# Expert lookup: two weighted sums behind their own products, eight rows summed on TensorE, and the cross-attention's finish reordered

## The chip, the cores and the metric

One core of a Trainium2 chip runs the whole kernel in one launch. The metric is the device time of one execution in microseconds (us), the median of several runs. The engines are named as in the profile: PE is TensorE (PEld its weight loads), DVE is VectorE, ACT is ScalarE, POOL is GpSimd and SP is SyncE, which issues most DMAs.

## The reference, cut to what matters

The model has twelve layers over `x` of shape (2, 128, 256): two batches of 128 tokens. The change lies in the ninth, an expert lookup (L2F), and in the tenth, a cross-attention with linear features (L3X). In the lookup every token has 8 heads, and every head picks 8 of 2048 experts:

```
de = down_embed[indices]                      # indices: (2, 128, 8 heads, 8 picks)
ue = up_embed[indices]
z = jnp.einsum('btd,bthkd->bthk', h, de)
z = act(z * jax.nn.softmax(sc, axis=-1))      # act = silu
out = jnp.einsum('bthk,bthkd->btd', z, ue)    # x = x + out
```

In the cross-attention the context side (`kv`, `k_sum`) doesn't depend on `x`. The query side does:

```
q_prime = relu(einsum('bhnd,fd->bhnf', heads(layernorm(x), Wq, bq), Wqf))
out = einsum('bhmf,bhfe->bhme', q_prime, kv) / (einsum('bhmf,bhf->bhm', q_prime, k_sum)[..., None] + 1e-8)
x = x + merge(out) @ Wo.T + bo
```

## The kernel before

Tokens lie on the 128 partitions. `layer_L2F` writes one program for each engine, and each engine runs its program in that order, with semaphores between engines. Nothing is scheduled by a planner: the order of the code is the order on the engine.

**The lookup's end.** The work is cut into 16 chunks, one for each batch and head (chunk 8 and later are batch 1). A chunk's 8 expert rows (128 numbers of `down_embed`, then 256 of `up_embed`) are gathered for all tokens by 8 indirect DMAs on POOL (line 2415) into one of four slots of `rows`; a slot is free again when the weighted sum of the chunk that had it is done (semaphore `s_used`). The last chunk is gathered as two pieces of 4 rows, so there are 17 pieces, numbered 0 to 16; pieces 15 and 16 are the halves of the last chunk. For a piece DVE does two things:

- `products(m)`: the 8 rows times `h` (L2636), a sum over 128 (L2637), times the softmax weight (L2638), which gives `z`.
- `weighted_sum(m)`: ACT has made exp(-z) (L2507, `exp_z`); DVE adds 1, inverts and multiplies (L2646, L2647, L2649), which gives 8 weights for each token; then for each row `x = row * weight + x` (L2651), 8 instructions that each need the one before.

The loop at the end of the DVE program runs `products(m)` and then `weighted_sum(m - 1)`, so that ACT's exp of a piece lies behind the sums of the piece before it.

**The cross-attention** runs its context side on PE and ACT under the lookup. When `x` of a batch is complete, DVE takes its moments (`moments3`, L2662), POOL the inverse root, DVE the norm (`norm3`), and `finish(b, n)` runs in steps n = 0 to 6 on PE: 0 turns the normed `x` (L2180), 1 makes the queries (L2330), 2 and 3 the two halves of the features (L2339), 4 the read of the summary (L2346, bank `bank_kv[b]`), 5 turns the result (L2352), 6 multiplies by Wo (L2357). ACT copies between the steps: the queries in two halves (L2494), the features with a ReLU (L2498), the turned result (L2502). DVE divides (`divided`, L2689 to L2693) and adds the output to `x` (`add_out`, L2701). `finish(0, ...)` up to step 4 lies earlier, under the lookup. Batch 1 has to wait for the last weighted sum. `idle_products` (L270) are matmuls of the identity whose result nobody reads.

## Time and profile before

| what | value |
|---|---|
| time, median of 3 runs | 1156.78 us (1155.86 to 1159.64) |
| the profiled execution's own time | 1157.84 us |
| its span, first to last instruction | 1156.0 us |
| DVE busy | 684.7 us (59%) |
| PE busy | 1047.1 us (91%) |
| POOL busy | 171.1 us (15%) |
| mean granted TensorE clock | 0.97 of full speed |

Times inside the trace count from the start of the span. The part that the change touches lies between about 942 us (the last chunks of the lookup) and about 1001 us (the start of the next layer), some 5% of the span; shares over the whole span say little about it, so it is read from the timeline of that stretch.

### The profile page before, as it was taken

Reading aid. Unit: us, or ns where it says so; the run is one execution under the profiler, and the core shown is the slowest. Engines: PE = TensorE matmul, PEld = TensorE weight load, DVE = VectorE, ACT = ScalarE, POOL = GpSimd, SP = SyncE. Lnnn points to the kernel's source line nnn. Section 1 sums busy time; section 2 is a strip of 40 time slices with the busy share of each in tenths; the row PEclk is TensorE's granted clock in tenths of the full one; section 3 lists DMA queues with packets and bytes.
Section 4 is the critical chain, followed back from the end, with each engine's and each line's share of the span. In section 5 each row is a group of like instructions: output and inputs, shape, how many; then the busy total and the mean of one; then the engine's idle time right before and its main releaser. Section 6 shows DMA issues by size and latency. Waiting matters only on the chain.

```text
span 1156.0 us, 23042 instructions
## 1 busy us (share of the span) xinstructions
PE 1047.1 (91%) x9407; PEld 724.5 (63%) x9407; DVE 684.7 (59%) x1514; ACT 484.8 (42%) x1093; POOL 171.1 (15%) x178
## 2 busy tenths in 40 slices
PE   7989899998998899999999998898999980877998
PEld 6866566655886455555555665677666660756776
DVE  4544367765326867765566652646668987475332
ACT  2112156674323235555555676443445440132332
POOL 0003400000000000000000000002777775000000
PEclk9999989999999989999999999999999995898999
DMA  9311300001202100000000000202556554005661
GB/s 352 125 67 43 141 2 2 2 2 73 115 1 93 81 1 2 2 2 1 2 1 2 2 3 2 88 1 85 151 149 193 148 146 117 16 23 209 225 228 55
DMA packets 17015, 85.37 MB, mean 74 GB/s; under 512 B 3216, under 2 KB 4240, under 8 KB 13200
## 3 DMA queue, kind: packets, MB, share of 16 engines
q1 hardware_dynamic: 8720, 58.74, 13.3%
q0 software_dynamic: 8192, 25.17, 7.7%
q8 instruction: 75, 1.23, 0.4%
q14 instruction: 28, 0.23, 0.1%
HBM read 83.64 MB, written 0.26 MB: 73 GB/s over the span
## 4 chain that ended last, share of the span: by engine, by line
PE 68%; DVE 15%; POOL 8%; issue 5%; ACT 2%; DMA 1%; POOLq 0%; SPq 0%; DVEq 0%; ACTq 0%
PE L2X_bank_ring L1708 8%; PE L2X_bank_ring L1724 7%; POOL L2F_rows L2415 6%; PE L2X_bank_read L1738 6%; PE L1X_banks_scores L941 3%; DVE x L2651 3%; PE L2X_bank_ring L3760 3%; PE L3F_bank_y L3432 3%; PE L1X_bank_proj L3710 2%; PE L1A_bank_qk L1192 2%; PE L0X_bank_moments L475 2%; PE L0X_bank_k L464 2%; PE L3F_bank_gate_up L3392 2%; PE L1X_bank_read L957 2%; PE L2X_bank_ring L3775 2%
## 5 line engine op out<-in xcount | busy, mean ns | idle before, releaser
L1980 DVE TENSOR_REDUCE L2X_max_parts<-L2X_bank_ring 128x1 f32<-128x512 f32 x256 | 158.1, 683 | 83.8 <-PE L2X_bank_ring L1708 83.8
L1891 ACT ACTIVATE L2X_context_exp<-L2X_bank_ring 128x384 f32<-128x384 f32 (+1 forms) x384 | 144.0, 462 | 70.0 <-PE L2X_bank_ring L1724 67.3
L2415 POOL DMA_INDIRECT L2F_rows<-in_L2F_embed_dram,L2F_expert x128 | 133.0, 1039 | 56.2 <-issue 37.7
L1041 ACT ACTIVATE L1X_probs<-L1X_clipped,L1X_drop,L1X_keep 128x1024 f32<-128x1024 f32 x64 | 78.4, 1239 | 41.6 <-DVE L1X_clipped L1092 29.5
L1092 DVE TENSOR_SCALAR L1X_clipped<-L1X_banks_scores 128x1024 f32<-128x1024 f32 x64 | 75.4, 1219 | 33.6 <-PE L1X_banks_scores L941 30.7
L1738 PEld LDWEIGHTS L2X_bank_read<-L2X_context_exp,L2X_context_v_ones 128*32 128x32 f32 x2048 | 50.2, 109 | 44.4 <-issue 34.1
L1738 PE MATMUL L2X_bank_read<-L2X_context_exp,L2X_context_v_ones 128*32 128x128 f32 x2048 | 75.9, 277 | 1.1 <-ACT L2X_context_exp L1891 0.8
L2651 DVE SCALAR_TENSOR_TENSOR x<-L2F_rows,L2F_expert_weight,x 128x256 f32<-128x256 f32 x128 | 62.6, 489 | 4.6
L222 POOL TENSOR_TENSOR L2A_ln_var_inv_sqrt<-L2A_ln_var_plus_eps,consts 128x2 f32<-128x2 f32 x1 | 0.7, 697 | 349.2 <-DVE L2A_ln_var_plus_eps L217 349.2
L2518 ACT ACTIVATE L3X_k_features<-L2F_banks_pair 128x1024 f32<-128x1024 f32 x32 | 32.8, 1024 | 41.9 <-PE L2F_banks_pair L2286 41.9
L1708 PE MATMUL L2X_bank_ring<-L1X_kT,L2X_q_masked 32*128 32x512 f32 x224 | 47.1, 661 | 1.1 <-DVE L2X_q_masked L2007 1.1
L941 PE MATMUL L1X_banks_scores<-L1X_q_blocks,L1X_kT 32*128 32x256 f32 x512 | 38.5, 417 | 7.6 <-issue 3.4
L1724 PE MATMUL L2X_bank_ring<-L2X_q_and_max,L1X_kT 32*128 32x256 f32 (+1 forms) x384 | 41.5, 473 | 0.0
L957 PE MATMUL L1X_bank_read<-L1X_probs,L1X_v_ones 128*32 128x128 f32 x1024 | 39.8, 278 | 1.4 <-ACT L1X_probs L1041 1.4
L3568 DVE SCALAR_TENSOR_TENSOR L3F_silu<-L3F_tanh,L3F_bank_gate_up 128x192 f32<-128x192 f32 x17 | 6.0, 353 | 57.4 <-ACT L3F_tanh L3492 57.4
L957 PEld LDWEIGHTS L1X_bank_read<-L1X_probs,L1X_v_ones 128*32 128x32 f32 x1024 | 24.5, 109 | 24.0 <-issue 21.4
L2286 PE MATMUL L2F_banks_pair<-slot,L3X_kT 64*128 64x256 f32 x256 | 36.3, 402 | 0.8 <-ACT L3X_kT L2477 0.8
L464 PE MATMUL L0X_bank_k<-slot,ctxT 128*128 128x256 f32 x128 | 32.2, 397 | 5.2 <-DMA ctxT<-in_ctxT_dram 5.2
L2299 PE MATMUL L2F_bank_sim<-slot,ctxT 128*128 128x256 f32 x128 | 36.2, 405 | 0.0
L2636 DVE TENSOR_TENSOR L2F_rows<-L2F_rows,L2F_h 128x1024 f32<-128x1024 f32 (+1 forms) x17 | 19.8, 1162 | 27.5 <-DMA L2F_rows<-in_L2F_embed_dram,L2F_expert 27.2
L2310 PEld LDWEIGHTS L2F_bank_sim<-L3X_k_features,L3X_v_ones 128*34 128x34 f32 x512 | 25.8, 111 | 15.8 <-issue 15.8
L270 PE MATMUL L2F_bank_sim<-consts 128*128 128x128 f32 x52 | 8.1, 323 | 30.2 <-DVE L2F_z L2638 30.2
(672 smaller groups left out, 2130.0 us busy)
## 6 DMA issues: line engine op xcount, KB each, us to landing
L3F_expert_weights<-in_L3F_experts_dram SPq DMA_DIRECT2D x16, 1280.0 KB, 5.6
L0X_tokens<-in_L0X_tokens_dram SPq DMA_DIRECT2D x8, 512.0 KB, 15.1
ctxT<-in_ctxT_dram SPq DMA_DIRECT2D x7, 512.0 KB, 13.5
slot<-in_L1A_dram SPq DMA_DIRECT2D x1, 3584.0 KB, 11.7
slot<-in_L0F_dram SPq DMA_DIRECT2D x1, 3072.0 KB, 11.1
slot<-in_L1A_groups_dram SPq DMA_DIRECT2D x2, 1536.0 KB, 7.9
slot<-in_L2A_dram SPq DMA_DIRECT2D x1, 3072.0 KB, 11.3
slot<-in_L2F_dram SPq DMA_DIRECT2D x1, 2476.5 KB, 9.3
```

Of the source, the lines that this page charges most:

```text
L464: m = nc.tensor.matmul(bank_k[i % 3][:, u * D:(u + 1) * D], env.ctx(k, b, 2 * t + u), wk[:, k, :], start=(k == 0), stop=(k == KC - 1))
L941: i = nc.tensor.matmul(pair_s[(2 * n + r // 2) % NPAIR][:, at:at + 2 * P], kT[b][lo:lo + 32, c, t * P:(t + 1) * P], rhs, start=True, stop= ...
L957: i = nc.tensor.matmul(bank_o[32 * j:32 * j + 32, col:col + P], vop[:, t, h * VW:h * VW + 32], pr[:, u % NP, at:at + P], start=(t == 0 and ...
L1041: nc.scalar.activation(pr[:, u % NP, :], sc[:, u % NP, :], ACT.Exp, bias=drop[:, n:n + 1], scale=keep[:, n:n + 1]).then_inc(s_p, 1)
L1092: nc.vector.tensor_scalar(sc[:, u % NP, :], pair_s[u % NPAIR][:, :], CLIP, -CLIP, ALU.min, ALU.max).then_inc(s_cl, 1)
L1708: nc.tensor.matmul(bank[:, :], qm[32 * g:32 * g + 32, b, c, j, :], cT[s % SETS][32 * g:32 * g + 32, blk * 512:(blk + 1) * 512], start=True ...
L1724: nc.tensor.matmul(bank[:, 0:width(s)], cT[s % SETS][32 * g:32 * g + 32, t * P:(t + 1) * P], qx[32 * g:32 * g + 32, s % 2, 0:width(s)], st ...
L1738: i = nc.tensor.matmul(bank_o[32 * g:32 * g + 32, j * P:(j + 1) * P], cvp[:, t, h * VW:h * VW + 32], ex[:, n % NE, g, j * P:(j + 1) * P], ...
L1891: nc.scalar.activation(ex[:, n % NE, g, 0:width(s)], bank_of(s_e, done(n) + g + 1)[:, 0:width(s)], ACT.Exp, scale=SCALE).then_inc(s_e, 1)
L1980: nc.vector.tensor_reduce(parts[:, j, g, blk:blk + 1], bank_of(s_ft, n)[:, :], AX, ALU.max).then_inc(s_ft, 1)
L2415: pool.indirect_dma_start(out=rows[:, r, k, :], out_offset=None, in_=env.dram["L2F_embed"], in_offset=bass.IndirectOffsetOnAxis(idx[:, b, ...
L2651: i = nc.vector.scalar_tensor_tensor(out=env.x[:, b, :], in0=rows[:, r, k, P:EMB], scalar=wt[:, m % 3, k:k + 1], in1=env.x[:, b, :], op0=A ...
```

## The change

Four edits, all in `layer_L2F`:

1. From piece 12 on, DVE runs the weighted sum of a piece right behind its own products: `weighted_sum(12)` goes ahead of `products(13)`, then `weighted_sum(13)` and `weighted_sum(14)` stand behind `products(13)` and `products(14)`. The two halves of the last chunk have both products first, then both sets of weights, then both sums.
2. Eight of the last 16 rows are not summed by DVE: rows 4 to 7 of chunk 14 and rows 2, 3, 6, 7 of chunk 15. ACT makes a diagonal matrix of each row's weights (identity times weight, 128x128), PE multiplies the diagonal by the row (128x256) and adds all eight into one bank (`mix`), and DVE adds that bank to `x` at the end, behind a wait for it.
3. The 18 idle products ahead of the finish of batch 1 become 3 ahead of the last four `mix` matmuls and 8 behind them.
4. In the finish: ACT signals each half of the queries by itself, and step 2 waits for the first half alone; step 4 waits for the halves of the features one by one; step 6 of batch 0 moves behind step 4 of batch 1, and 4 idle products behind it go; on DVE `add_out(0)` moves behind `divided(1)`.

```diff
+    BY_PRODUCT = {last - 1: (4, 5, 6, 7), last: (2, 3), last + 1: (6, 7)}
...
@@ PE
-                pe.wait_ge(s_q3c, b + 1)
+                pe.wait_ge(s_q3c, KC * b + half + 1)
...
-                pe.wait_ge(s_qfc, 2 * (b + 1))
                 for j in range(NPAIR):
+                    if j % 4 == 0:
+                        pe.wait_ge(s_qfc, 2 * b + j // 4 + 1)
...
+        def mix(m):
+            r = ring[pieces[m][0]]
+            for q, (n, k) in enumerate(by_product):
+                if n == m:
+                    pe.wait_ge(s_diag, q + 1)
+                    i = nc.tensor.matmul(bank_mix[:, 0:D], diagonal[:, q, :], rows[:, r, k, P:EMB], start=(q == 0),
+                                         stop=(q == len(by_product) - 1))
+            if m == last + 1:
+                i.then_inc(s_mix, 1)
...
+        mix(last - 1)
         pe.wait_ge(s_z, len(pieces))
-        idle_products(M, bank_v, 18)
+        idle_products(M, bank_v, 3)
+        mix(last)
+        mix(last + 1)
+        idle_products(M, bank_v, 8)
         finish(1, 0, bank_k, bank_k, None, bank_k)
...
         finish(1, 3, None, None, (bank_p0, bank_p1), None)
+        finish(1, 4, None, None, None, None)
         finish(0, 6, None, None, None, bank_kv[0])
-        finish(1, 4, None, None, None, None)
-        idle_products(M, bank_v, 4)
         finish(1, 5, bank_k, None, None, None)
...
@@ ACT
+        def diagonals(m):
+            act.wait_ge(s_wt, m - last + 2)
+            if m == last - 1:
+                act.wait_ge(s_used, m - 1)
+            for q, (n, k) in enumerate(by_product):
+                if n == m:
+                    nc.scalar.activation(diagonal[:, q, :], env.const("ident"), ACT.Copy,
+                                         scale=wt[:, m % 3, k:k + 1]).then_inc(s_diag, 1)
...
-        for m in range(len(exp_step), len(pieces)):
+        for m in range(len(exp_step), last):
             exp_z(m)
+        diagonals(last - 1)
+        exp_z(last)
+        exp_z(last + 1)
+        diagonals(last)
+        diagonals(last + 1)
...
@@ DVE
-        for m in range(len(pieces) + 1):
+        for m in range(len(pieces)):
...
-            if m < len(pieces):
-                products(m)
-            if m:
+            if m == DIRECT:
+                weighted_sum(m - 1)
+            products(m)
+            if DIRECT <= m < last:
+                weighted_sum(m)
+            elif m and m < last:
                 weighted_sum(m - 1)
...
+        weights(last)
+        weights(last + 1)
+        sums(last)
+        sums(last + 1)
+        dve.wait_ge(s_mix, 1)
+        chain3(nc.vector.tensor_tensor(env.x[:, 1, :], env.x[:, 1, :], bank_mix[:, 0:D], ALU.add))
         moments3(1)
         norm3(1)
         divided(0)
         kv_blocks(1)
+        divided(1)
         add_out(0, bank_kv[0])
-        divided(1)
         add_out(1, bank_k)
```

`DIRECT` is 13 and `last` is 15. `weights(m)` is the first half of the old `weighted_sum` (it signals ACT for the pieces in `BY_PRODUCT`), `sums(m)` the second half without the rows that PE takes.

**DVE, the pieces 12 to 14.** The first row is the sums of piece 11; the rows `L2F_rows<-L2F_rows,L2F_h`, `L2F_z<-L2F_rows` and `L2F_z<-L2F_z,L2F_softmax` are the products of a piece, the three after them the weights. Before:

```order
L2651 SCALAR_TENSOR_TENSOR x<-L2F_rows,L2F_expert_weight,x 128x256 x8
L2636 TENSOR_TENSOR L2F_rows<-L2F_rows,L2F_h 128x8x128
L2637 TENSOR_REDUCE L2F_z<-L2F_rows 128x8
L2638 TENSOR_TENSOR L2F_z<-L2F_z,L2F_softmax 128x8
L2646 TENSOR_SCALAR L2F_z_exp<-L2F_z_exp 128x8
L2647 RECIPROCAL L2F_z_exp<-L2F_z_exp 128x8
L2649 TENSOR_TENSOR L2F_expert_weight<-L2F_z,L2F_z_exp 128x8
L2651 SCALAR_TENSOR_TENSOR x<-L2F_rows,L2F_expert_weight,x 128x256 x8
L2636 TENSOR_TENSOR L2F_rows<-L2F_rows,L2F_h 128x8x128
```

The same place on DVE with the change, from the sums of piece 11 to the products of piece 14:

```order
L2692 SCALAR_TENSOR_TENSOR x<-L2F_rows,L2F_expert_weight,x 128x256 x8
L2676 TENSOR_SCALAR L2F_z_exp<-L2F_z_exp 128x8
L2677 RECIPROCAL L2F_z_exp<-L2F_z_exp 128x8
L2679 TENSOR_TENSOR L2F_expert_weight<-L2F_z,L2F_z_exp 128x8
L2692 SCALAR_TENSOR_TENSOR x<-L2F_rows,L2F_expert_weight,x 128x256 x8
L2669 TENSOR_TENSOR L2F_rows<-L2F_rows,L2F_h 128x8x128
L2670 TENSOR_REDUCE L2F_z<-L2F_rows 128x8
L2671 TENSOR_TENSOR L2F_z<-L2F_z,L2F_softmax 128x8
L2676 TENSOR_SCALAR L2F_z_exp<-L2F_z_exp 128x8
L2677 RECIPROCAL L2F_z_exp<-L2F_z_exp 128x8
L2679 TENSOR_TENSOR L2F_expert_weight<-L2F_z,L2F_z_exp 128x8
L2692 SCALAR_TENSOR_TENSOR x<-L2F_rows,L2F_expert_weight,x 128x256 x8
```

The weights and sums of piece 12 now stand ahead of the products of piece 13, and those of piece 13 ahead of the products of piece 14.

**DVE, the end of the lookup**, from the products of the last half-chunk (piece 16) to the moments of batch 1. Before:

```order
L2636 TENSOR_TENSOR L2F_rows<-L2F_rows,L2F_h 128x4x128
L2637 TENSOR_REDUCE L2F_z<-L2F_rows 128x4
L2638 TENSOR_TENSOR L2F_z<-L2F_z,L2F_softmax 128x4
L2646 TENSOR_SCALAR L2F_z_exp<-L2F_z_exp 128x4
L2647 RECIPROCAL L2F_z_exp<-L2F_z_exp 128x4
L2649 TENSOR_TENSOR L2F_expert_weight<-L2F_z,L2F_z_exp 128x4
L2651 SCALAR_TENSOR_TENSOR x<-L2F_rows,L2F_expert_weight,x 128x256 x4
L2646 TENSOR_SCALAR L2F_z_exp<-L2F_z_exp 128x4
L2647 RECIPROCAL L2F_z_exp<-L2F_z_exp 128x4
L2649 TENSOR_TENSOR L2F_expert_weight<-L2F_z,L2F_z_exp 128x4
L2651 SCALAR_TENSOR_TENSOR x<-L2F_rows,L2F_expert_weight,x 128x256 x4
L2662 BN_STATS L2F_ln_stats<-x 128x6
```

The same place on DVE with the change (the bank in `L2F_banks_pair` is the one that PE's eight products are added into):

```order
L2669 TENSOR_TENSOR L2F_rows<-L2F_rows,L2F_h 128x4x128
L2670 TENSOR_REDUCE L2F_z<-L2F_rows 128x4
L2671 TENSOR_TENSOR L2F_z<-L2F_z,L2F_softmax 128x4
L2676 TENSOR_SCALAR L2F_z_exp<-L2F_z_exp 128x4
L2677 RECIPROCAL L2F_z_exp<-L2F_z_exp 128x4
L2679 TENSOR_TENSOR L2F_expert_weight<-L2F_z,L2F_z_exp 128x4
L2676 TENSOR_SCALAR L2F_z_exp<-L2F_z_exp 128x4
L2677 RECIPROCAL L2F_z_exp<-L2F_z_exp 128x4
L2679 TENSOR_TENSOR L2F_expert_weight<-L2F_z,L2F_z_exp 128x4
L2692 SCALAR_TENSOR_TENSOR x<-L2F_rows,L2F_expert_weight,x 128x256 x4
L2782 TENSOR_TENSOR x<-x,L2F_banks_pair 128x256
L2707 BN_STATS L2F_ln_stats<-x 128x6
```

Eight additions of a row to `x` behind the last products became four, and one addition of the bank came in, behind a wait for PE.

**PE, the finish of batch 1**, from its features (`L2F_banks_pair<-L2F_pair_scores,slot`) on; `L2F_bank_sim` is `bank_kv` of either batch or the idle bank. Before:

```order
L2339 MATMUL L2F_banks_pair<-L2F_pair_scores,slot 128x128 x8
L2357 MATMUL L2F_bank_sim<-slot,L3X_yT 128x256 x2
L2346 MATMUL L2F_bank_sim<-L2F_pair_scores,L2F_sim 128x34 x8
L270 MATMUL L2F_bank_sim<-consts 128x128 x4
L2352 MATMUL L2F_bank_keys<-consts,L2F_pair_scores 128x128 x2
L270 MATMUL L2F_bank_sim<-consts 128x128 x4
L2357 MATMUL L2F_bank_keys<-slot,L3X_yT 128x256 x2
```

The same place on PE with the change:

```order
L2344 MATMUL L2F_banks_pair<-L2F_pair_scores,slot 128x128 x8
L2352 MATMUL L2F_bank_sim<-L2F_pair_scores,L2F_sim 128x34 x8
L2363 MATMUL L2F_bank_sim<-slot,L3X_yT 128x256 x2
L2358 MATMUL L2F_bank_keys<-consts,L2F_pair_scores 128x128 x2
L270 MATMUL L2F_bank_sim<-consts 128x128 x4
L2363 MATMUL L2F_bank_keys<-slot,L3X_yT 128x256 x2
```

The output product of batch 0 stands behind the read of batch 1, no longer ahead of it, and the first four idle products are gone.

## Rows read from the trace of the kernel before

**Rows 1.** The page: shares of the chain that ended last, by engine.

```profile
PE 68%; DVE 15%; POOL 8%; issue 5%; ACT 2%; DMA 1%; POOLq 0%; SPq 0%; DVEq 0%; ACTq 0%
```

**Rows 2.** Chain of waits, 920 to 1012 us: start, duration, engine, tile, line.

```profile
963.35 2.99 DMA L2F_rows<-in_L2F_embed_dram,L2F_expert
...
1000.00 0.43 DVE x L2701
```

**Rows 3.** Timeline of DVE: start, duration, what; in brackets the idle time before.

```profile
949.68 4.18 DVE L2651 SCALAR_TENSOR_TENSOR x<-L2F_rows,L2F_expert_weight,x 128x256 f32<-128x256 f32 x8
955.84 1.23 DVE L2636 TENSOR_TENSOR L2F_rows<-L2F_rows,L2F_h 128x1024 f32<-128x1024 f32 x1 [1.97 <-DMA L2F_rows<-in_L2F_embed_dram,L2F_expert]
...
966.44 1.23 DVE L2636 TENSOR_TENSOR L2F_rows<-L2F_rows,L2F_h 128x1024 f32<-128x1024 f32 x1 [3.18 <-DMA L2F_rows<-in_L2F_embed_dram,L2F_expert]
...
968.95 0.17 DVE L2638 TENSOR_TENSOR L2F_z<-L2F_z,L2F_softmax 128x8 f32<-128x8 f32 x1
969.04 0.17 DVE L2646 TENSOR_SCALAR L2F_z_exp<-L2F_z_exp 128x8 f32<-128x8 f32 x1
...
969.67 4.18 DVE L2651 SCALAR_TENSOR_TENSOR x<-L2F_rows,L2F_expert_weight,x 128x256 f32<-128x256 f32 x8
973.89 0.69 DVE L2636 TENSOR_TENSOR L2F_rows<-L2F_rows,L2F_h 128x512 f32<-128x512 f32 x1
...
975.42 0.17 DVE L2646 TENSOR_SCALAR L2F_z_exp<-L2F_z_exp 128x8 f32<-128x8 f32 x1
...
985.05 2.05 DVE L2651 SCALAR_TENSOR_TENSOR x<-L2F_rows,L2F_expert_weight,x 128x256 f32<-128x256 f32 x4
987.13 0.43 DVE L2662 BATCH_NORM_STATS2 L2F_ln_stats<-x 128x6 f32<-128x256 f32 x1
```

**Rows 4.** Timeline of POOL, the gathers of the last two chunks.

```profile
956.49 1.40 POOL L2415 DMA_INDIRECT L2F_rows<-in_L2F_embed_dram,L2F_expert  x1 [0.30 <-issue]
...
960.72 0.95 POOL L2415 DMA_INDIRECT L2F_rows<-in_L2F_embed_dram,L2F_expert  x1 [0.30 <-issue]
...
968.80 0.96 POOL L2415 DMA_INDIRECT L2F_rows<-in_L2F_embed_dram,L2F_expert  x1 [0.31 <-issue]
...
973.95 1.46 POOL L2415 DMA_INDIRECT L2F_rows<-in_L2F_embed_dram,L2F_expert  x1 [0.30 <-issue]
```

**Rows 5.** Tile `L2F_rows` on POOL, 973 to 976 us: the last two gathers, issue to landing.

```profile
DMA to landing us min/median/max: 3.1/3.4/3.6
```

**Rows 6.** Timeline of ACT: the exp of piece 14, the queries of batch 1.

```profile
969.15 0.21 ACT L2507 ACTIVATE L2F_z_exp<-L2F_z 128x8 f32<-128x8 f32 x1 [10.39 <-DVE L2F_z L2638]
...
991.23 0.63 ACT L2494 ACTIVATE L2F_pair_scores<-L2F_bank_keys,slot 128x128 f32<-128x128 f32 x2 [1.25 <-PE L2F_bank_keys L2330]
```

**Rows 7.** Timeline of PE; one matmul of this type stands as two instructions.

```profile
981.88 5.91 PE L270 MATMUL L2F_bank_sim<-consts 128*128 128x128 f32 x36 [30.15 <-DVE L2F_z L2638]
...
991.91 2.05 PE L2339 MATMUL L2F_banks_pair<-L2F_pair_scores,slot 128*128 128x128 f32 x16 [0.50 <-ACT L2F_pair_scores L2494]
993.80 1.03 PE L2357 MATMUL L2F_bank_sim<-slot,L3X_yT 128*128 128x256 f32 x4
994.74 1.94 PE L2346 MATMUL L2F_bank_sim<-L2F_pair_scores,L2F_sim 128*128 128x34 f32 x16
...
1005.26 3.27 PE L3120 MATMUL L3A_bank_scores<-L3A_xT,slot 128*128 128x256 f32 x8 [0.69 <-ACT L3A_xT L262]
```

**Rows 8.** Windows of PE: length, busy (instructions), granted clock, DMA share, GB/s.

```profile
954.00:955.00 1.00, 0.00 (x0) 0.80 0.54 134
...
984.00:985.00 1.00, 1.00 (x6) 0.50 0.00 0
985.00:986.00 1.00, 1.00 (x10) 0.84 0.00 0
...
1006.00:1007.00 1.00, 1.00 (x3) 0.50 0.00 0
```

**Rows 9.** Timeline of SP's queue in the last layer (L3F).

```profile
1037.33 3.83 SPq L3361 DMA_DIRECT2D L3F_expert_weights<-in_L3F_experts_dram  x4
```

More of the change, by code:

```diff
@@ L2493, in finish @@
                 for c in range(KC):
-                    i = nc.scalar.activation(qT3[:, c, :], bank_q[:, D + c * P:D + (c + 1) * P], ACT.Identity, bias=w3("bq")[:, c:c + 1])
-                i.then_inc(s_q3c, 1)
+                    nc.scalar.activation(qT3[:, c, :], bank_q[:, D + c * P:D + (c + 1) * P], ACT.Identity,
+                                         bias=w3("bq")[:, c:c + 1]).then_inc(s_q3c, 1)
             if n in (2, 3):
@@ L2638, in products, with weights @@
             nc.vector.tensor_tensor(zz[:, m % 3, lo:hi], zz[:, m % 3, lo:hi], soft[:, b, h, lo:hi], ALU.mult).then_inc(s_z, 1)
-        def weighted_sum(m):
+        def weights(m):
             n, lo, hi = pieces[m]
-            b, h = chunks[n]
-            r = ring[n]
             dve.wait_ge(s_ze, m + 1)
@@ L2648, in weighted_sum, with sums @@
             dve.wait_ge(s_z, m + 1)
-            chain(nc.vector.tensor_tensor(wt[:, m % 3, lo:hi], zz[:, m % 3, lo:hi], ze[:, m % 3, lo:hi], ALU.mult))
-            for k in range(lo, hi):
+            i = nc.vector.tensor_tensor(wt[:, m % 3, lo:hi], zz[:, m % 3, lo:hi], ze[:, m % 3, lo:hi], ALU.mult)
+            if m in BY_PRODUCT:
+                i.then_inc(s_wt, 1)
+                dve.wait_ge(s_wt, m - last + 2)
+            else:
+                chain(i)
+        def sums(m):
+            n, lo, hi = pieces[m]
+            b, h = chunks[n]
+            r = ring[n]
+            ks = [k for k in range(lo, hi) if k not in BY_PRODUCT.get(m, ())]
+            for k in ks:
                 i = nc.vector.scalar_tensor_tensor(out=env.x[:, b, :], in0=rows[:, r, k, P:EMB], scalar=wt[:, m % 3, k:k + 1],
                                                    in1=env.x[:, b, :], op0=ALU.mult, op1=ALU.add)
-                if k < hi - 1:
+                if k != ks[-1]:
                     chain(i)
@@ L2656, in weighted_sum @@
             dve.wait_ge(s_used, m + 1)
+        def weighted_sum(m):
+            weights(m)
+            sums(m)
         chain3 = Chain(dve, s_chain3)
```

8 lines of the change are left out of this document (6 added, 2 removed).

## The prediction

> **What bounds the kernel now.** I read the page first, for how the chain that ended last is spread [rows 1]: mostly PE, but 15% of it DVE and 8% POOL, so some stages have another limit than PE. The chain of waits from 920 us on shows which: POOL's gathers lead to the landing of chunk 14's last rows, asked for at 963.35 us [rows 2]; from there DVE is on the chain to the moments of batch 1 at 987.13 us [rows 3], and the finish of the cross-attention then runs to the last addition to `x` at 1000.00 us [rows 2]. The timeline of DVE says more: it sits idle 1.97 us ahead of the products of piece 13 and 3.18 us ahead of those of piece 14, waiting for gathers, and from 966.44 us on works without a break to 987.13 us [rows 3]. So up to 966.4 us the gathers set the pace, and behind it 20.7 us of DVE work. POOL issues its last gather at 973.95 us [rows 4]; it lands 3.1 to 3.6 us later [rows 5], at 977.05 to 977.55 us. DVE came to those rows only at 980.2 us (the sums of piece 14 start their weights at 975.42 and take 4.8 us) [rows 3]. DVE is thus about 2.7 us behind the data, and has the weights and sums of pieces 15 and 16 still to do.
>
> PE does nothing in this stretch: it waits 30.15 us, and its 36 idle instructions start at 981.88 us [rows 7]. Its clock fell while it sat idle (0.80 granted in the microsecond from 954 us, on the way from 2.4 to 1.2 GHz) was still low in the microsecond from 984 us, with PE at work since 981.88, and came back within the next [rows 7, 8].
>
> What follows waits for `x`: the largest later load, the weights of the last layer, is issued at 1037.33 us, a layer further on [rows 9]. A gain before 1000 us should arrive at the end whole, except for the clock's luck (below).
>
> **The change, part by part.** Durations are those of [rows 3] where no other group is named. A weighted sum of eight takes 4.85 us (969.04 to 973.89), products of eight 2.60 us to the next instruction and 2.68 to the end of `z` (966.44 to 968.95 + 0.17), products of four 1.53 us (973.89 to 975.42), one set of weights 0.63 us (969.04 to 969.67), one addition of a row 0.52 us (2.08 for four, 985.05 to 987.13).
>
> *The reordering.* `weighted_sum(12)` starts where the sums of piece 11 end, at 953.89 us (949.68 + 4.18 and a gap), in time that was idle or that held products which can wait. It ends at 958.74. The products of piece 13 follow, `z` at 961.42. Now the sums want ACT's exp of this very `z`. The exp of piece 14 started 0.03 us after its `z` and took 0.21 us [rows 6]; with 0.04 us back, the weights start at 961.70, which costs 0.36 us against the old order. The sums of piece 13 end at 966.55. Piece 14 could start at 966.44, so it starts 0.1 us late: 4.85 us of sums went into 5.15 us of idle time. Its `z` is there at 969.23, the weights start at 969.51, and only four rows are left to DVE: 972.22. The products of piece 15 need rows asked for at 968.80 us [rows 4], landed by 972.4 us; they end at 974.0. Then DVE waits for the last gather. I take its landing at 977.5 us, the later end, since products run beside the last gathers in either order. Products of piece 16: `z` at 979.1 us. Two sets of weights, 980.3; four rows, 982.4 us.
>
> *The eight rows on PE.* Behind the last `z` PE does 3 idle products (6 instructions, 1.0 us at 5.91 us for 36 [rows 7]): 980.1. The diagonals of piece 15 wait for its weights (979.7 us). No row shows such an activation; the nearest, two copies of 128x128 with a bias, took 0.63 us [rows 6], so they are ready at 980.3 and those of piece 16 at 981.0. Even at twice that ACT keeps ahead of PE's last matmuls at the low clock. The four diagonals of piece 14 are made from 970.2 us on, about 1.3 us of ACT ahead of an exp that is wanted at 974.0: hidden. Their matmuls too, under DVE's wait.
> The four late matmuls are eight instructions of 128x256. Eight such took 3.27 us at the low clock (1005.26 us, granted 0.50) [rows 7, 8]; four took 1.03 us at the full one [rows 7], so eight some 1.9. From 980.3 us on that is 983.5 or 982.2 us. DVE's addition of the bank (0.43 us [rows 2]) is queued ahead of the moments and with them of everything, and waits for the later of PE and its own sums (982.4): the moments start at 984.0 or 982.9 us, a gain of 3.1 to 4.2 us on 987.13. PE takes up work at 979.1 us after an idle stretch, as it did at 981.88, and was then at the low clock for over three microseconds [rows 7, 8]; the four matmuls would end little later than that. I take 3.3 us, near the low end.
>
> *The clock behind it.* PE is then busy without a gap from 979.1 us to about 985, and the finish starts about 986, with the clock back. The smaller number of idle products costs nothing as long as this holds.
>
> *The finish.* Step 2 of batch 1 started at 991.91 us, behind both query copies (0.63 us for the pair from 991.23); waiting for the first alone saves about 0.27 us [rows 6, 7]. Step 6 of batch 0 lay between the features and the read, 993.80 to 994.74, 0.94 us [rows 7]; behind the read it is covered by DVE's division. The second ReLU is then the next thing that could hold the read, at its fifth of eight products; the read's first half (about 0.95 of its 1.94 us) covers it to within 0.1 us. Together 1.1 to 1.25 us; I take 1.2. `add_out(0)` behind `divided(1)` lies under PE's last steps.
>
> Queues: POOL issues the same gathers in the same order and SP nothing new. Sum: 3.3 + 1.2 = 4.5 us. Against the profiled execution's own time, 1157.84 us, that is 1153.3; this execution was 1.06 us over the median of 1156.78, so the median to expect is 1152.3 us.
>
> *A rule against it.* The last gather becomes the bound, so whatever slows POOL now counts. A gather beside the products took 1.40 us (956.49) and 1.46 us (973.95), one beside the row additions 0.95 us (960.72), the same as one with nothing beside it [rows 3, 4]. The change leaves about as many products beside gathers and puts four more row additions there, so by the rows the landing stays. The Trainium skill (SBUF — State Buffer, Who interferes with whom) says that a VectorE instruction with two SBUF inputs contends with a GpSimd instruction that reads SBUF. That fits the products; but the row additions have two SBUF inputs as well, and there the trace doesn't show it. By the rule the sum would be that of the second rival below, 1154.3 us.
>
> **The rivals.**
> - *The clock is back for the late matmuls.* PE has done the first four of them from about 970 us on; if that brings the clock up and it stays up, the moments start at 982.9: gain 4.2 + 1.2, 1151.4 us. Against it: PE's last work before had ended at 951.7 us (981.88 less 30.15), and in the microsecond from 954 the clock was falling already [rows 7, 8]; between the first four and the last four PE sits idle some 5 us again.
> - *The gathers stretch.* If each of four row additions (0.5 us) held a gather for its whole length, the landing and all behind it would be 2 us later: gain 2.5 us, 1154.3. The 0.95 us at 960.72 speaks against it [rows 4].
> - *The next layers' clock.* At 1006 us the clock is low too [rows 8], though PE had worked shortly before. Shifting PE's work may take this stretch away or lengthen it: eight instructions take 3.27 us instead of 1.9, so 1.4 us per such piece either way. Upward: 1153.7 to 1155.
> - *The gain was hidden anyway.* If POOL's end moves with DVE, only the finish's 1.2 us remain: 1155.6.
> - *Slower.* If the clock drops between the last idle product and the finish or within it, PE's steps of the finish run at the low clock. Those in [rows 7], 2.05 + 1.94 + 1.03 = 5.0 us, would double: +0.5 us on balance, 1157.3. With the turns and the queries, at most all 12.9 us from the moments to the end of `x`, it is 1165.2 at the worst. It decides from 4.5 us of loss on. Against it: in the old order PE also ran out of idle products before the finish (at 987.79 us, 0.66 us behind the start of the moments), and the finish ran at the full clock, four instructions in 1.03 us [rows 3, 7].
>
> **How the numbers follow.** A change within 0.3% (3.5 us) is about what this measurement can't tell from none; it reaches down to 1153.3. Chances: forecast 0.55 (its own range 1151.6 to 1153.4), clock back early 0.13, gathers stretch 0.09, next layers' clock 0.13, hidden 0.05, slower 0.05. Faster: nine tenths of the first, the second whole, a third of the fourth, 0.67; slower 0.05; the rest, 0.28, the same. For eight in ten: from 1149.8 us (early clock, and 1.4 us back in the next layer) to 1155.2 (the gathers or the next layer's clock).
>
> **What would show it.** Right: no idle time of DVE ahead of piece 14, a wait of 3 to 4 us ahead of piece 16, the moments of batch 1 between 982.9 and 984.2 us, PE as the last releaser of the bank's addition, and from the moments to the end of `x` 11.7 us instead of 12.9. Wrong: gathers of over 1 us beside row additions, a landing after 978.5 us, a low granted clock behind 986 us, or DVE's own sums ending behind PE.

## The result, and the profile after

The changed kernel takes 1153.51 us (median of 11 runs, 1150.76 to 1157.11), the kernel before in the same rounds 1156.78 (11 runs, 1155.31 to 1160.58): a ratio of 0.9964, 95% interval 0.995 to 0.9977, which is 4.2 us less (2.7 to 5.8). The medians alone lie 3.3 us apart. The forecast was 1152.3, a ratio of 0.9961. The time came out near the forecast. The stage did not: its first term was mis-sized, and the traces show where.

The profiled execution took 1155.48 us, with a span of 1153.9 us (before: 1157.84 and 1156.0). On the page the chain that ended last has less DVE and more POOL than in [rows 1]:

```profile
PE 69%; DVE 11%; POOL 10%; issue 5%; ACT 2%; DMA 2%; POOLq 0%; SPq 0%; DVEq 0%; ACTq 0%
```

The timeline of DVE answers to [rows 3]: products (L2669), weights (L2676 to L2679), sums (L2692), the new addition of the bank (L2782), the moments (L2707), the last addition to `x` (L2746).

```profile
968.14 1.23 DVE L2669 TENSOR_TENSOR L2F_rows<-L2F_rows,L2F_h 128x1024 f32<-128x1024 f32 x1
...
970.66 0.17 DVE L2671 TENSOR_TENSOR L2F_z<-L2F_z,L2F_softmax 128x8 f32<-128x8 f32 x1
971.10 0.35 DVE L2676 TENSOR_SCALAR L2F_z_exp<-L2F_z_exp 128x8 f32<-128x8 f32 x1 [0.28 <-ACT L2F_z_exp L2526]
...
971.99 2.04 DVE L2692 SCALAR_TENSOR_TENSOR x<-L2F_rows,L2F_expert_weight,x 128x256 f32<-128x256 f32 x4
974.07 0.69 DVE L2669 TENSOR_TENSOR L2F_rows<-L2F_rows,L2F_h 128x512 f32<-128x512 f32 x1
...
978.98 0.69 DVE L2669 TENSOR_TENSOR L2F_rows<-L2F_rows,L2F_h 128x512 f32<-128x512 f32 x1 [3.30 <-DMA L2F_rows<-in_L2F_embed_dram,L2F_expert]
...
980.42 0.16 DVE L2671 TENSOR_TENSOR L2F_z<-L2F_z,L2F_softmax 128x4 f32<-128x4 f32 x1
...
981.72 2.05 DVE L2692 SCALAR_TENSOR_TENSOR x<-L2F_rows,L2F_expert_weight,x 128x256 f32<-128x256 f32 x4
985.81 0.42 DVE L2782 TENSOR_TENSOR x<-x,L2F_banks_pair 128x256 f32<-128x256 f32 x1 [2.04 <-PE L2F_banks_pair L2372]
986.27 0.43 DVE L2707 BATCH_NORM_STATS2 L2F_ln_stats<-x 128x6 f32<-128x256 f32 x1
...
997.98 0.42 DVE L2746 TENSOR_TENSOR x<-x,L2F_bank_keys 128x256 f32<-128x256 f32 x1 [1.91 <-PE L2F_bank_keys L2363]
```

The idle time ahead of piece 14 (3.18 us before) is gone, and DVE now waits 3.30 us for the last gather: it is no longer behind the data. But its own sums end at 983.77 us, and then it waits 2.04 us for PE. From the moments to the last addition it is 11.71 us, where it was 12.87 [rows 2, 3]. PE's timeline, against [rows 7], says what DVE waits for (L2372 is `mix`):

```profile
972.45 3.78 PE L2372 MATMUL L2F_banks_pair<-L2F_rows 128*128 128x256 f32 x8 [20.76 <-ACT L2F_rows L2568]
980.64 1.65 PE L270 MATMUL L2F_bank_sim<-consts 128*128 128x128 f32 x6 [4.41 <-DVE L2F_z L2671]
982.08 3.62 PE L2372 MATMUL L2F_banks_pair<-L2F_rows 128*128 128x256 f32 x8
985.49 2.49 PE L270 MATMUL L2F_bank_sim<-consts 128*128 128x128 f32 x16
...
990.78 2.05 PE L2344 MATMUL L2F_banks_pair<-L2F_pair_scores,slot 128*128 128x128 f32 x16 [0.24 <-ACT L2F_pair_scores L2513]
992.72 1.94 PE L2352 MATMUL L2F_bank_sim<-L2F_pair_scores,L2F_sim 128*128 128x34 f32 x16
```

The late products took 3.62 us for eight instructions, with three idle products (1.65 us) ahead of them. The windows of PE (length, busy share with instructions, granted clock, DMA share, GB/s; before: [rows 8]) show why:

```profile
975.00:976.00 1.00, 1.00 (x3) 0.50 0.37 137
976.00:977.00 1.00, 0.23 (x1) 0.81 0.60 152
978.00:979.00 1.00, 0.00 (x0) 1.00 0.30 118
979.00:980.00 1.00, 0.00 (x0) 0.89 0.00 0
980.00:981.00 1.00, 0.36 (x1) 0.50 0.00 0
...
985.00:986.00 1.00, 1.00 (x5) 0.50 0.00 0
986.00:987.00 1.00, 1.00 (x8) 0.70 0.00 0
```

The first four matmuls (972.45 us on) did bring the clock back to 2.4 GHz, but only as they ended; PE then sat idle, and the clock was back at 1.2 GHz as the last four began. It rose again when these were over. POOL's gathers beside the row additions mostly kept their 0.95 us (three took 1.06 to 1.18), those that began beside products did not [rows 4]:

```profile
956.58 1.18 POOL L2434 DMA_INDIRECT L2F_rows<-in_L2F_embed_dram,L2F_expert  x1 [0.30 <-issue]
...
960.69 1.48 POOL L2434 DMA_INDIRECT L2F_rows<-in_L2F_embed_dram,L2F_expert  x1 [0.30 <-issue]
...
974.27 1.31 POOL L2434 DMA_INDIRECT L2F_rows<-in_L2F_embed_dram,L2F_expert  x1 [0.30 <-issue]
975.89 0.95 POOL L2434 DMA_INDIRECT L2F_rows<-in_L2F_embed_dram,L2F_expert  x1 [0.30 <-issue]
```

### The profile page after: what moved, and what is told of

Its sections match the earlier page's. It is cut to its first block, busy times and chain, and to the rows that moved or that the text cites. A ratio compares the mean times of both kernels' runs of the same rounds, so it can differ in the third digit from the quotient of the medians.

```text
span 1153.9 us, 23033 instructions
## 1 busy us (share of the span) xinstructions
PE 1052.0 (91%) x9401; PEld 727.8 (63%) x9401; DVE 681.5 (59%) x1507; ACT 487.2 (42%) x1101; POOL 171.4 (15%) x178
## 3 DMA queue, kind: packets, MB, share of 16 engines
q8 instruction: 75, 1.23, 0.4%
## 4 chain that ended last, share of the span: by engine, by line
PE 69%; DVE 11%; POOL 10%; issue 5%; ACT 2%; DMA 2%; POOLq 0%; SPq 0%; DVEq 0%; ACTq 0%
POOL L2F_rows L2434 8%; PE L2X_bank_ring L1708 8%; PE L2X_bank_ring L1724 7%; PE L2X_bank_read L1738 6%; PE L1X_banks_scores L941 3%; PE L2X_bank_ring L3814 3%; PE L3F_bank_y L3486 3%; PE L1X_bank_proj L3764 2%; PE L1A_bank_qk L1192 2%; PE L0X_bank_moments L475 2%; PE L0X_bank_k L464 2%; PE L3F_bank_gate_up L3446 2%; PE L1X_bank_read L957 2%; PE L2X_bank_ring L3829 2%; PE L3F_bank_gathered L3435 2%
## 5 line engine op out<-in xcount | busy, mean ns | idle before, releaser
L2434 POOL DMA_INDIRECT L2F_rows<-in_L2F_embed_dram,L2F_expert x128 | 133.3, 1041 | 56.2 <-issue 37.7
L2692 DVE SCALAR_TENSOR_TENSOR x<-L2F_rows,L2F_expert_weight,x 128x256 f32<-128x256 f32 x120 | 58.6, 488 | 4.3
L2669 DVE TENSOR_TENSOR L2F_rows<-L2F_rows,L2F_h 128x1024 f32<-128x1024 f32 (+1 forms) x17 | 19.7, 1161 | 26.1 <-DMA L2F_rows<-in_L2F_embed_dram,L2F_expert 25.9
L2315 PE MATMUL L2F_bank_sim<-L3X_k_features,L3X_v_ones 128*34 128x128 f32 x512 | 34.0, 276 | 0.0
```

What stands on the lines that cost most here:

```text
L2315: i = nc.tensor.matmul(bank_kv[b][lo:lo + 2 * VW, at:at + P], vo[:, n % NB, j * 2 * VW:(j + 1) * 2 * VW], kf[:, n % NB, j, :, :].rearrange ...
L2434: pool.indirect_dma_start(out=rows[:, r, k, :], out_offset=None, in_=env.dram["L2F_embed"], in_offset=bass.IndirectOffsetOnAxis(idx[:, b, ...
L2692: i = nc.vector.scalar_tensor_tensor(out=env.x[:, b, :], in0=rows[:, r, k, P:EMB], scalar=wt[:, m % 3, k:k + 1], in1=env.x[:, b, :], op0=A ...
```

## How the runs are compared

Executions differ by up to 5.6 us in when the stage begins (first gather of chunk 12 at 930.65 to 936.25 us), so each profile is read in three stretches, in us: **gathers**, from the first gather of chunk 12 to the landing of the last one (the start of piece 16's products where DVE waited for them; else an estimate: the issue of the last gather plus 3.6 us, the longest of [rows 5], since that gather ran beside products and took 1.46 us; where DVE waited, it took 0.95 and landed 3.1 to 3.2 us behind its issue); **landing to moments**; **finish**, from the moments to the last addition to `x`. The gain is what the three together lost against the first row. e4, r3, s3 and s4 were executed once each. The ratio is to the kernel before on the same chip.

| kernel | gathers | landing to moments | finish | gain | ratio (95%) |
|---|---|---|---|---|---|
| before | 45.42 | 9.58 | 12.87 | | |
| before again (s4) | 45.63 | 9.59 | 12.86 | -0.2 | |
| the change | 45.97 | 7.29 | 11.71 | 2.9 | 0.9964 (0.995 to 0.9977) |
| the change again (r1) | 45.94 | 7.29 | 11.72 | 2.9 | 0.9969 (0.9952 to 0.9986) |
| e1, finish alone | 45.53 | 9.58 | 11.71 | 1.1 | 0.9988 (0.9967 to 1.001) |
| e2, no products on PE | 44.95 | 6.91 | 11.72 | 4.3 | 0.9974 (0.9956 to 0.9991) |
| e3, PE kept busy | 45.86 | 5.29 | 11.71 | 5.0 | 0.9962 (0.9945 to 0.9979) |
| e4, old order | 45.58 | 5.88 | 11.71 | 4.7 | |
| r2, old order again | 45.65 | 5.87 | 11.71 | 4.6 | 0.9964 (0.9952 to 0.9976) |
| r3, without the 3 idle | 46.37 | 6.99 | 11.80 | 2.7 | |
| r4, piece 15 ahead | 45.41 | 6.01 | 11.72 | 4.7 | 0.9945 (0.9932 to 0.9957) |
| s1, fewer idle | 46.36 | 4.65 | 11.71 | 5.2 | 0.9951 (0.9929 to 0.9973) |
| s2, no idle | 45.77 | 5.65 | 12.56 | 3.9 | 0.9962 (0.9947 to 0.9978) |
| s3, halves alone | 45.57 | 9.59 | 12.45 | 0.3 | |

The last two stretches repeat within 0.01 us between two executions of one kernel (three kernels were profiled twice); the intervals of the times are 2.8 to 5.1 us wide. So the causes are read from the last two stretches, and the times only have to agree with them. The first stretch is less steady: from its first gather to its 15th, where DVE's order is still the same in all these kernels, it took 18.9 to 19.9 us (19.2 in the kernel before), so that up to 0.7 us of a gain arises ahead of the place where DVE's order was changed.

## The experiments

**e1: the finish alone.** The kernel before with edit 4 only.

```diff
-                pe.wait_ge(s_q3c, b + 1)
+                pe.wait_ge(s_q3c, KC * b + half + 1)
...
+        finish(1, 4, None, None, None, None)
         finish(0, 6, None, None, None, bank_kv[0])
-        finish(1, 4, None, None, None, None)
-        idle_products(M, bank_v, 4)
...
```

> The kernel before with the fourth edit alone (query halves signalled apart, feature halves waited for apart, output product of batch 0 behind the read of batch 1). From the start of the products of piece 12 to the moments of batch 1 the kernel before took 40.7 us and the change 38.4; from these moments to the last addition to x 12.9 and 11.7. If the edits are independent, this kernel takes 40.7 and 11.7, and its time is 1.2 us under the kernel before. If the finish gained only because PE came to it in another state of the clock, it takes 12.9 us or something between.

The finish fell from 12.87 to 11.71 us, the stretch ahead of it stayed at 9.58. The time (1155.76 against 1158.84 us, 0.9988) can't tell 1.2 us from nothing; the trace can.

**e2: no products on PE.** The change without the eight products: DVE sums all 16 rows, PE does 18 idle products as before.

```diff
-    BY_PRODUCT = {last - 1: (4, 5, 6, 7), last: (2, 3), last + 1: (6, 7)}
+    BY_PRODUCT = {}
...
```

The lines that make, use and wait for the products go with it.

> The change without the second and third edit: DVE sums all 16 rows itself, PE does 18 idle products as before. Theory: the eight products gain nothing, since PE makes the last four at the low clock and DVE waits 2.0 us for them; the last z then lies 32.8 us behind the start of the products of piece 12 as in the change, two sets of weights take 1.2 us and eight rows 4.2, so the moments come at 38.1 us (change: 38.4). Rival: the products carry the gain and DVE's eight rows cost their full price on top: 40.2 us or more. Time: the theory says within 0.5 us of the change, the rival 2 us more.

DVE's timeline of this kernel, the products of piece 16 and the eight sums of pieces 15 and 16:

```profile
975.60 0.69 DVE L2661 TENSOR_TENSOR L2F_rows<-L2F_rows,L2F_h 128x512 f32<-128x512 f32 x1 [0.99 <-DMA L2F_rows<-in_L2F_embed_dram,L2F_expert]
...
978.35 4.13 DVE L2684 SCALAR_TENSOR_TENSOR x<-L2F_rows,L2F_expert_weight,x 128x256 f32<-128x256 f32 x8
```

With the reordering alone DVE already waits for the last gather, and the moments come 6.91 us behind the landing: 0.4 us sooner than in the change. In the change's order, with PE as it runs there, the eight products gained nothing at all; the reordering did the work.

**e3: PE kept busy.** The change with 18 more idle products behind the first four matmuls, so that PE doesn't stop ahead of the last four.

```diff
         mix(last - 1)
+        idle_products(M, bank_v, 18)
         pe.wait_ge(s_z, len(pieces))
```

> The change with 18 idle products between the first four and the last four matmuls with diagonals, so that PE has no idle stretch of 4.4 us ahead of the last ones. Theory: the last four run at the full clock (under 2 us, not 3.6), end before DVE's own four rows, and the moments come at 36.5 us behind the start of the products of piece 12 (change: 38.4), some 1.9 us sooner. Rival: the late matmuls wait for ACT's diagonals, one by one, and a faster clock changes little: 38 us or more. A second rival: the idle products overrun the last z at the low clock and the moments come later than 38.4 us.

PE's timeline, and behind it DVE's last sums and the addition of the bank:

```profile
969.99 3.78 PE L2372 MATMUL L2F_banks_pair<-L2F_rows 128*128 128x256 f32 x8 [19.84 <-ACT L2F_rows L2569]
973.56 5.59 PE L270 MATMUL L2F_bank_sim<-consts 128*128 128x128 f32 x42
979.14 1.99 PE L2372 MATMUL L2F_banks_pair<-L2F_rows 128*128 128x256 f32 x8
```

```profile
979.30 2.05 DVE L2693 SCALAR_TENSOR_TENSOR x<-L2F_rows,L2F_expert_weight,x 128x256 f32<-128x256 f32 x4
981.38 0.42 DVE L2783 TENSOR_TENSOR x<-x,L2F_banks_pair 128x256 f32<-128x256 f32 x1
```

The window of PE in which the late products run:

```profile
980.00:981.00 1.00, 1.00 (x7) 1.00 0.00 0
```

The same eight instructions take 1.99 us at the full clock instead of 3.62 at the low one, DVE's wait of 2.04 us is gone, and the moments come 5.29 us behind the landing: 2.0 us sooner than in the change, with nothing else altered. So the low clock under the late products costs the change 2.0 us of this stretch.

**e4 and r2: the old order with the products.** DVE sums each piece up to piece 14 behind the products of the next, as before; the eight products stay on PE, and the two halves of the last chunk end as in the change.

```diff
-    DIRECT = 13
+    DIRECT = 99
...
-            elif m and m < last:
+            elif m and m <= last:
```

> The change with the old order of the pieces (weighted sum of a piece behind the products of the next), the products with diagonals kept. Theory: DVE has 4.85 us of sums less to do in its idle time, reaches the products of piece 16 at 31.8 us behind the start of those of piece 12 instead of 31.2, and PE's last matmuls at the low clock end last: the moments at 39.0 us. So the reordering would be worth 0.6 us when eight rows lie on PE. Rival: the reordering carries most of the gain, and without it the moments come at 40 us or later.

> The changed kernel with VectorE's old order of products and sums up to piece 15 (each sum behind the products of the next piece), the eight products on PE kept, now in rounds. Theory (its one time, 1150.22 us, was as much luck as gain: its stage was 1.4 us shorter than the change's from landing to moments, and the landing moved by half a microsecond): median 1151.5 to 1153 us, 5.7 to 6.1 us from the landing to the moments, eight late instructions in about 2 us. Rival (the new order costs more than that, since the exp's way out and back is paid twice): 1150 to 1151 us.

The one execution of e4 gave 1150.22 us; the median of r2 is 1154.74 us, over the 1151.5 to 1153 expected, on a chip where the kernel before took 1159.08 (0.9964). That first time was luck, the stretch of 5.9 us was not. PE's timeline of r2:

```profile
978.04 3.63 PE L2372 MATMUL L2F_banks_pair<-L2F_rows 128*128 128x256 f32 x8 [24.62 <-ACT L2F_rows L2568]
981.51 0.83 PE L270 MATMUL L2F_bank_sim<-consts 128*128 128x128 f32 x6
982.25 1.99 PE L2372 MATMUL L2F_banks_pair<-L2F_rows 128*128 128x256 f32 x8
```

And a window of PE under the last four:

```profile
983.00:984.00 1.00, 1.00 (x6) 1.00 0.00 0
```

My first theory had PE at the low clock here too, and fell. In the old order the first four matmuls come later, at 978.04 us; PE goes from them through the idle products into the last four without a gap, and these run at the full clock. And DVE comes to piece 16 only about 0.6 us behind its landing, for the products have taken four rows of piece 14 off it. So the reordering and the products take off the same 2.7 us of DVE's lateness: the reordering alone leaves none of it (e2), the products alone 0.6 us (r2). Both together come out behind either alone: the moments lie 7.29 us behind the landing in the change, 6.91 in e2 and 5.87 in r2. With the products on PE the new order is a loss of 1.4 us in this stretch, since it brings the first four matmuls forward and so opens the gap of 4.41 us behind them. With that gap filled (e3, 5.29) the two together beat the products alone, by 0.6 us.

**r1: the change again**, unaltered.

> The changed kernel once more, unaltered. Theory (the late products run at the low clock because PE has stood idle since about 974 us; this belongs to the order of the work, not to one execution): PE's clock is low again under the last eight instructions of the products, these take 3.3 to 3.7 us, VectorE waits 1.9 to 2.2 us for them, and the moments of batch 1 start 7.1 to 7.4 us after the last gather has landed. Rival (the clock's fall there was chance): the eight take about 2 us and the moments come 5.3 to 5.9 us after the landing. Time 1153 to 1154 us by either.

All of it repeats: eight late instructions in 3.62 us, a wait of 2.04 us, 7.29 us from landing to moments. The clock's fall there belongs to the order of the work. The median, 1156.14 us, is over the 1153 to 1154 expected, on a chip where the kernel before took 1159.08; the ratio, 0.9969, is near that of the change.

**r3: without the three idle products.**

```diff
         pe.wait_ge(s_z, len(pieces))
-        idle_products(M, bank_v, 3)
         mix(last)
```

> The changed kernel without the three idle products between the last z and the late products on PE. Theory (these took 1.65 us at the low clock and outlasted the diagonals by some 0.6 us): the late products start 0.5 to 0.7 us sooner against the last z, still at the low clock (3.3 to 3.7 us), and the moments come 6.6 to 6.9 us after the landing instead of 7.29. Rival (the three bring the clock back sooner, so that without them the products' end stays where it was or comes later): 7.2 us or more.

6.99 us, 0.3 less than the change, where I expected 0.4 to 0.7 less. PE's late products, and its window ahead of them:

```profile
984.45 3.75 PE L2372 MATMUL L2F_banks_pair<-L2F_rows 128*128 128x256 f32 x8 [5.44 <-ACT L2F_rows L2567]
```

```profile
980.00:981.00 1.00, 0.00 (x0) 0.50 0.63 143
```

The late instructions start 1.23 us behind the start of the last `z` (983.22 to 984.45 us) instead of 1.66 (980.42 to 982.08): without the idle products they wait for ACT's diagonals. They take 3.75 us instead of 3.62. So in this one execution the three idle products delay the late ones by 0.4 us and give a third of that back. The clock stayed at 0.50 behind the first four matmuls here; the rise to 1.00 in between, as in the change, is not there every time.

**r4, s1, s2: piece 15 in the wait.** DVE has 3.3 us to wait for the last gather. Here it weighs and sums piece 15 in that time, so that only piece 16 stands behind the landing; PE gets idle products around it (r4: 4, 18 and 6; s1: 4, 10 and 4; s2: none).

```diff
         mix(last - 1)
+        idle_products(M, bank_v, 4)
+        mix(last)
+        idle_products(M, bank_v, 18)
         pe.wait_ge(s_z, len(pieces))
-        idle_products(M, bank_v, 3)
-        mix(last)
+        idle_products(M, bank_v, 6)
         mix(last + 1)
...
+        diagonals(last)
         exp_z(last + 1)
-        diagonals(last)
...
-            if DIRECT <= m < last:
+            if DIRECT <= m:
                 weighted_sum(m)
...
-        weights(last)
-        weights(last + 1)
-        sums(last)
-        sums(last + 1)
```

> The changed kernel with piece 15 finished (weights, two rows on VectorE, two as products) in the wait for the last gather, so that only piece 16 stands behind the landing, and PE kept busy with idle products in that wait (4 between the products of pieces 14 and 15, 18 behind those of piece 15, 6 behind the last z, for the 3 of the change). Worked out from the stage: products of four 1.45 us, exp's way and weights 1.34, two rows 1.03, bank 0.46: 4.3 us from the landing to the moments, against 7.29 in the change and 5.29 with PE kept busy alone. Theory (behind the landing DVE's chain and PE's clock are what counts): the moments 4.2 to 4.6 us after the landing, time 1150 to 1151.5 us. Rival (piece 15's two row additions, now beside the last gathers, hold POOL up): landing 0.5 to 1 us later, time 1151.5 to 1152.5 us.

> The kernel that finishes piece 15 alone, with 10 idle products instead of 18 behind the products of piece 15 and 4 instead of 6 behind the last z. There the 48 idle instructions took 5.52 us at the full clock and held the last four matmul instructions back to 982.18 us, 2.06 us behind VectorE's own rows. Theory (these idle products alone were too long): 28 instructions take 3.2 us, VectorE no longer waits for PE, the moments come 4.2 to 4.5 us after the last gather has landed (6.0 to 6.1 there), and the time falls by 1.3 to 1.9 us against that kernel: a ratio of 0.9925 to 0.994 to the kernel before. Rival (with less work PE's clock falls in the wait): the last four instructions take 1.6 us or more and the moments come after 5 us.

> The same kernel without any idle products between the products of piece 14 and the last ones (those behind them stay). What the low clock costs by itself: the last four instructions take 1.6 to 1.9 us instead of 1.03 and VectorE waits some 0.5 to 0.8 us for them, so the moments come 4.8 to 5.2 us after the landing; the finish still runs at the full clock (11.7 us from the moments to the end of x). Time 0.4 to 0.8 us over that of the kernel with fewer idle products. Rival (the clock is up anyway, since PE works on piece 15 shortly before): no difference in the stage.

PE's timeline behind the products of piece 15, of r4, then s1, then s2:

```profile
976.82 5.52 PE L270 MATMUL L2F_bank_sim<-consts 128*128 128x128 f32 x48
982.18 1.03 PE L2372 MATMUL L2F_banks_pair<-L2F_rows 128*128 128x256 f32 x4
```

```profile
977.92 2.39 PE L270 MATMUL L2F_bank_sim<-consts 128*128 128x128 f32 x20
980.68 1.16 PE L270 MATMUL L2F_bank_sim<-consts 128*128 128x128 f32 x8 [0.36 <-DVE L2F_z L2673]
981.96 1.13 PE L2372 MATMUL L2F_banks_pair<-L2F_rows 128*128 128x256 f32 x4
```

```profile
982.02 2.05 PE L2372 MATMUL L2F_banks_pair<-L2F_rows 128*128 128x256 f32 x4 [2.99 <-ACT L2F_rows L2567]
983.86 3.62 PE L270 MATMUL L2F_bank_sim<-consts 128*128 128x128 f32 x16
987.27 0.63 PE L2185 MATMUL L2F_bank_keys<-consts,L2F_xn 128*128 128x128 f32 x2
```

In r4 the idle products themselves were the last thing that DVE waited for: I had sized them too long by about 2 us, and the moments came after 6.01 us instead of 4.2 to 4.6. With s1 they come after 4.65 us, the best of all, a little over the 4.2 to 4.5 expected since PE's end still holds DVE for 0.69 us. In s2, with no idle products, the last four instructions take 2.05 us (expected 1.6 to 1.9), and the low clock reaches past them: the 16 idle instructions behind take 3.62 us instead of 1.95 and hold the first turn of the finish, which lengthens to 12.56 us. This I had not expected. The windows around that turn (it starts at 987.27 us):

```profile
986.00:987.00 1.00, 1.00 (x6) 0.50 0.00 0
987.00:988.00 1.00, 1.00 (x8) 0.59 0.00 0
```

So the low clock costs 1.0 us ahead of the moments and 0.85 in the finish. Both r4 (0.9945, 1151.76 us) and s1 (0.9951, 1152.35 us) beat the kernel before; against the change (0.9964) their intervals overlap, so that they are faster than it is shown by the stretches alone. Nor do the times show s1 faster than r4: its 0.9951 misses the 0.9925 to 0.994 expected, and in its profile the gathers took 0.95 us longer.

**s3: the halves alone.** The kernel before with the separate signals of the query and feature copies, step 6 of batch 0 left where it was.

```diff
-                pe.wait_ge(s_q3c, b + 1)
+                pe.wait_ge(s_q3c, KC * b + half + 1)
...
-                pe.wait_ge(s_qfc, 2 * (b + 1))
                 for j in range(NPAIR):
+                    if j % 4 == 0:
+                        pe.wait_ge(s_qfc, 2 * b + j // 4 + 1)
```

> The kernel before with the halves of the finish alone (each query copy and each feature copy signals by itself), step 6 of batch 0 left ahead of the read. Theory (the prediction's split: 0.27 us for the query halves, 0.9 us for the moved step 6): from the moments to the end of x 12.6 us, against 12.87 before and 11.71 with all of the edit. Rival (the halves carry more, for the read's first half can start sooner too): 12.3 us or less.

The finish took 12.45 us (moments at 991.41, last addition at 1003.86), between the two. The halves are worth 0.42 us: the features start 0.26 us sooner, and from there to the division it is 4.66 us instead of 4.81. Step 6, with the 4 idle products and `add_out(0)` that moved with it, is worth the other 0.74.

**s4: the kernel before again.**

> The kernel before once more, unaltered, to see what in its stage and behind it belongs to the order of the work and what to one execution. In all runs so far the moments came 9.6 us after the landing where the old order had no products, and the finish took 12.87 us; behind the end of x the twelve profiles so far run 154.1 to 156.3 us to the end of the span, and the short ones (154.1 to 154.7) all lack a stretch of about 4 us at the low clock that the kernel before and the change both show some 5 us behind the end of x. Theory (that stretch is not set by the change): the stage reads 9.5 to 9.7 and 12.8 to 12.9 us again, while the landing moves by up to 4 us and the remainder behind x lies anywhere from 154 to 156.3 us. Rival (the stretch belongs to the order of the old finish): it is there again, the remainder 155.8 to 156.2 us.

The stage reads the same to 0.02 us (9.59 and 12.86). Behind the last addition it ran 154.6 us to the end of the span, where the first execution ran 156.0. A stretch of low clock behind the stage is missing; at 1006 us it stood at 0.50 in [rows 8], and here, at the same distance from the end of `x`:

```profile
1007.00:1008.00 1.00, 1.00 (x5) 1.00 0.00 0
1008.00:1009.00 1.00, 1.00 (x6) 1.00 0.00 0
```

The eight instructions that took 3.27 us there [rows 7] took 1.99 here. Some 30 us later it is the other way round: the windows of PE from 1036 to 1042 us are at 0.50 here, those of the first execution from 1035 to 1041 at 1.00. One program has such a stretch in one execution and not in another; no run shows what decides it.

## Why the prediction came out as it did

*What bounds the stage.* Right. The gathers set the pace, DVE was late by its own backlog, and once this was gone DVE waited for the last gather (3.30 us, 3 to 4 forecast).

*The reordering.* Right in effect. From `z` to the sums it is 1.33 us (970.66 to 971.99), before 0.72 [rows 3]: 0.61 more, not 0.36. The way of the exp was as forecast (the weights start 0.44 us behind `z`, before 0.09); what I had not counted is that the weights' own instructions take 0.89 us behind that wait instead of 0.63. All of it lies under DVE's wait for the last gather.

*The landing.* I let it stay. It came 0.55 us later behind the first gather of chunk 12. Over the seven profiles of the new order with products the stretch is 45.95 us on average (45.41 to 46.37), over the six of the old order 45.56 (45.42 to 45.65). About half of that is not the change's: in the change's own profile 0.5 of the 0.55 us arises ahead of the 15th gather, where nothing on DVE differs yet. From the 15th gather to the landing it is 26.2 to 26.3 us in the old order, 26.3 to 26.6 in the new one with products, and 26.1 in e2. So the new order with products is worth about 0.2 us of later landing, a tenth of the second rival's price of 2 us. Gathers of over 1 us beside row additions, one of my signs of being wrong, did come (1.12 and 1.18 us), but the kernel before has them too: beside each run of eight additions one gather took 1.06 or 1.07 us, which my one row (960.72 us) missed:

```profile
972.57 1.07 POOL L2415 DMA_INDIRECT L2F_rows<-in_L2F_embed_dram,L2F_expert  x1 [0.30 <-issue]
```

The rule of the Trainium skill that was weighed there (SBUF — State Buffer, Who interferes with whom), by which a VectorE instruction with two SBUF inputs contends with a GpSimd instruction that reads SBUF, agrees with the traces for the products (1.3 to 2.0 us for gathers that began beside them, in the change and before) and hardly for the row additions, of which most gathers beside them took 0.95 us and the others 0.1 to 0.2 more.

*The eight rows on PE.* The step that failed. From the landing to the moments I had 6.5 us (977.5 to 984.0); it was 7.29. The mechanism was as forecast, PE the last releaser at the low clock; two sizes were off. Three idle products took 1.44 us to the next instruction, not 1.0: I had priced them from 36 instructions in 5.91 us [rows 7], which ran partly at the low and partly at the full clock [rows 8]. And the eight late instructions took 3.62 us, not 3.27. That price too was from a row at both levels, though I called it the low one: these eight began at 1005.26 us, and in that microsecond the clock was still at 0.90:

```profile
1005.00:1006.00 1.00, 0.74 (x3) 0.90 0.00 0
```

Diagonals took 0.33 us each and were not the limit in the change, as argued (they are in r3). So the first term of the sum, 3.3 us, is 9.58 - 7.29 - 0.55 = 1.7 us. Of the 1.6 us that it lacks, 0.8 are PE's, 0.55 the later landing, and 0.2 lay in the forecast itself, where I took 3.3 though the working gave 3.1.

*The finish.* Right: 1.16 us against 1.2. The split was off, 0.42 and 0.74 instead of 0.27 and 0.94: the halves of the queries gave the 0.26 us forecast, those of the features some 0.15 more.

*The sum.* The stage gives 2.9 us where 4.5 was forecast, in both profiles of the change. The time of the change (4.2 us less, 2.7 to 5.8) and of its repeat (0.9969: 3.6 us, 1.6 to 5.6) holds both. The median, 1153.51 us, is 1.2 us over the forecast and just outside its own range (1151.6 to 1153.4), within the eight in ten. That the ratio came out so close, 0.9964 against 0.9961, is in part luck; only the traces tell 2.9 from 4.5. Of the signs of being right all came but one: the moments lie 7.29 us behind the landing, where 982.9 to 984.2 us with a landing at 977.5 meant 5.4 to 6.7.

*The rivals.* The clock that is back for the late matmuls was a rival at 0.13: it didn't come by itself. The late matmuls ran at the full clock where PE worked on from the first four matmuls without a gap (e3, r2, r4) or with gaps of at most 0.4 us (s1). The price given there, 4.2 us to the moments, is about what e3 shows (9.58 - 5.29, less 0.44 of later landing, is 3.85). The low clock within the finish, my rival for slower, came in s2 (0.85 us) and barely in r3 (0.09 us), not in the change. The next layers' clock is real, 1.3 us for the eight instructions that I had named (3.27 against 1.99 in s4), but it comes and goes between executions of one kernel.

## What to carry to other kernels

When work is handed to an engine that has been idle, price it from rows that ran wholly at the clock found behind such an idle stretch, not from rows that ran at both levels; then ask what it would take to have the engine busy right up to the hand-over. TensorE's own idle work must end before the real work is ready: 48 idle instructions where 28 do cost 1.4 us of the gain. And where two edits remove the same lateness, test each alone before paying for both: here the two together, as the change has them, were slower from the landing to the moments than either.
